# Batched graph layer on one core: row sums of even batches from one added row, tops' mean and columns on Pool

## The chip, the core and the metric

One core of a Trainium2 chip runs the whole program. The metric is the device time of one execution in microseconds (us). PE is TensorE (matmuls), DVE is VectorE, ACT is ScalarE, POOL is GpSimd ("Pool" in the names of the change), SP is SyncE, whose queue issues all transfers.

## The reference

For each of 32 batches, x is a matrix of S = 256 rows (features) and N = 1024 columns (nodes):

```python
h = jnp.maximum(_layernorm(x, axis=-1), 0.0)
x = x + _L0_gnn_ref(h, adj, L0_gnn_b1, adj, L0_gnn_b2)
...
fv = x.mean(axis=1)
nf = fv / jnp.linalg.norm(fv, axis=1, keepdims=True)
sim = nf[:, :, None] * nf[:, None, :]
_, idx = jax.lax.top_k(sim, kk + 1)
idx = idx[..., 1:]
...
h = x @ W.T + b
return jnp.einsum('bij,bjh->bih', adj / deg, h)
```

The graph has a special form. Where every entry of fv is positive, each node's neighbours are the same eight: the nodes that hold places 2 to 9 of fv. So every column of the mixed result is a sum over eight fixed columns plus the node's own column, and the layer becomes a product of the weights with h, with a bias for each batch, plus a correction of the eight columns themselves. What has to be found for each batch is the row fv (the sum of h over its 256 rows), its largest nine entries, and the columns of h at eight of them. A general path, skipped at run time when all entries are positive, handles the rest.

## The kernel before

The 256 rows of a batch lie on 128 partitions in two halves (c = 0 and 1), each 1024 columns wide. PE multiplies in a format that keeps fewer bits than float32, so an operand y is split: y_hi is y rounded to that format, y_lo = y - y_hi, and a product is w_lo y_hi + w_hi y_hi + w_hi y_lo. `h_f` is h in float32; `h_hi` and `h_lo` are its parts, and `h_lo` lies in the place of `h_f`, so that forming it destroys `h_f`. `r_f`, `r_hi`, `r_lo` are the same for the first layer's result r.

**The row fv.** `sums` multiplies a selecting matrix `pick_row` with the rows that have to be added, 512 columns a matmul. For a batch these are h_hi of both halves and one row of 1024 that holds the sum of both h_lo (`lo_sum`, added by DVE in `sum_low`): three rows, six matmuls. The first four batches use both h_lo directly, eight matmuls. Then ACT copies fv out of PSUM (`copy_sums`, into `sim`) and counts its signs (`count_positive`), DVE finds the largest (`top_first`, `top_drop`, `top_rest`, `top_next`, `top_find`, `top_clamp`; the last writes `idx`), and POOL reads the eight indices and adds the two parts of the eight columns of h into `cols` (`gather`).

**The small product.** `top_product` multiplies the gathered columns of this pair, and the correction columns of the pair before, with the weights. From it come the bias of the first layer (`small_vectors`, `relu_bias`) and the correction `delta` of the eight columns (`copy_delta`), which POOL subtracts in `fix_tops`. The correction columns are made by `fix` on DVE (r's sum minus the tops' sum, times a constant, plus `r8_rest`) and `fix_cols` on ACT.

**Order.** Batches go in pairs. Each engine has an order of work for a pair, `pair(s)`, written out by hand, and an order for the opening (batches 0 to 3). Nothing else schedules: an engine works through its list and waits on semaphores (`wait_ge`) that others raise (`then_inc`). `s.k` is the first batch of the pair and the number after `s` is an offset to it: `low_h(s, 3, 0)` is half 0 of batch k + 3. Pairs run from k = 2 to k = 30; the even batches 4 to 30, fourteen of them, belong to the pairs 2 to 28. In one pair PE makes the first product of batch k, the second of batch k - 1, the sums of batches k + 2 and k + 3, the first product of k + 1 and the second of k; each product has two halves m of 12 matmuls. DVE makes layer norm's statistics (`bn`, `bn_end`, `variance`, `shift`), some `h_lo` (`low_h`), all `r_lo` (`low_r`), the row sums' low part, the search for the largest, and the residual (`out_half`, which also frees the PSUM half that the first product of two batches later writes). ACT makes `norm_h`, `high_h`, `relu_half`, `high_r`. POOL makes the other `h_lo`, the power -1/2 (`power`), `gather`, `fix_tops` and `keep_flag`. x of a batch stays in one of eight slots of `x_sb`; after POOL has fixed the tops of batch b, SP's queue stores the slot and then loads batch b + 8 into it:

```python
sp.wait_ge(q["fixed"], turn * XS + (i + 1))
sp.dma_start(out_dram[...], x_sb[:, i]).then_inc(x_stored[i], 16)
sp.wait_ge(x_stored[i], turn * 16 + 16)
sp.dma_start(x_sb[:, i], x_dram[...]).then_inc(x_loaded[i], 16)
```

`out_first(s)` at the end of DVE's list is `out_half(s, 0, 0)`, for which PE's next pair waits before its first matmul. In the opening PE also runs small filler matmuls (`keep_busy`).

## Time and profile before

| | |
|---|---|
| time, median of 3 runs | 443.42 us (443.27 to 443.97) |
| the profiled execution | 443.83 us |
| its span, first to last instruction | 442.0 us |
| busy: PE / DVE / ACT / POOL | 427.5 / 407.8 / 351.7 / 192.2 us |
| mean granted TensorE clock | 0.988 |
| moved by transfers | 67.75 MB, 153 GB/s over the span |

The span is what the profile sees; 1.8 us of the execution lie around it. A busy time is the sum of an engine's instructions, the share of the span says how full the engine is on average, and a wait shows only in the order of its instructions.

### The profile page before, as it was taken

What the parts mean: (1) busy time and instruction counts of PE and PEld (TensorE: products, weight loads), DVE (VectorE), ACT (ScalarE), POOL (GpSimd) and SP (SyncE); (2) the same over time, 40 slices, a digit from 0 to 9 for tenths busy, and PEclk for the clock granted to TensorE, in tenths of its full rate; (3) what the DMA queues carried; (4) which work ended last, traced back from release to release, by engine and by line L of the source; (5) the groups of instructions that cost most, each with busy time, mean ns of one, the idle gap of its engine ahead of it and who ended that gap; (6) DMA issues with size and microseconds to landing.
All of it is one profiled execution on the core that took longest, in us unless ns stands there. A gap on an engine that the chain in (4) does not pass through costs nothing.

```text
span 442.0 us, 7913 instructions
## 1 busy us (share of the span) xinstructions
PE 427.5 (97%) x2022; PEld 342.2 (77%) x2022; DVE 407.8 (92%) x690; ACT 351.7 (80%) x689; POOL 192.2 (43%) x582
## 2 busy tenths in 40 slices
PE   6798999999999999999999999999999999999996
PEld 6386778688787878878787887878788787878884
DVE  6989999999999999999999999999999999878454
ACT  3699978879798897979799797969979796994550
POOL 1243453625545452544554353464445346443112
PEclk9599999999999999999999999999999999999999
DMA  8910025264372627245270725427162632212225
GB/s 318 411 62 2 1 92 195 96 212 170 122 260 95 199 88 285 95 172 208 95 270 28 271 95 205 175 96 283 42 246 92 234 147 96 96 76 116 96 95 195
DMA packets 18346, 67.75 MB, mean 153 GB/s; under 512 B 1424, under 2 KB 1808, under 8 KB 18320
## 3 DMA queue, kind: packets, MB, share of 16 engines
q1 hardware_dynamic: 18320, 67.44, 41.5%
q8 instruction: 11, 0.18, 0.2%
q14 instruction: 15, 0.12, 0.1%
HBM read 33.88 MB, written 33.55 MB: 153 GB/s over the span
## 4 chain that ended last, share of the span: by engine, by line
PE 80%; DVE 9%; DMA 4%; issue 4%; ACT 2%; POOL 0%; DVEq 0%; POOLq 0%; SPq 0%; ACTq 0%
PE ps_main L1032 68%; PE ps_fv L1126 9%; DVE stats L721 3%; PE ps_top L1103 3%; DMA x_sb<-x_in 2%; DMA out<-x_sb 1%; DVE h_lo L809 1%; ACT h_f L413 1%; DVE lo_sum L828 1%; ACT h_hi L423 1%; PE ps_main L1043 1%; PE ps_fv L1032 1%; DVE found L698 1%; DVE sim_rest L687 1%; DVE top L693 1%
## 5 line engine op out<-in xcount | busy, mean ns | idle before, releaser
L472 ACT ACTIVATE r_f<-ps_main,relu_bias 128x1024 f32<-128x1024 f32 x64 | 71.3, 1114 | 51.3 <-PE ps_main L1032 46.1
L573 POOL TENSOR_TENSOR h_lo<-h_f,h_hi 128x1024 fp32r<-128x1024 f32 x30 | 76.6, 2553 | 63.4 <-ACT h_hi L423 63.2
L797 DVE SCALAR_TENSOR_TENSOR x_sb<-ps_main,bias,x_sb 128x1024 f32<-128x1024 f32 x62 | 78.9, 1274 | 7.5 <-PE ps_main L1032 6.1
L413 ACT ACTIVATE h_f<-x_sb,neg_mr,rstd 128x1024 f32<-128x1024 f32 x64 | 78.9, 1235 | 8.2 <-DVE neg_mr L740 8.2
L817 DVE SCALAR_TENSOR_TENSOR r_lo<-r_f,r,r_hi 128x1024 fp32r<-128x1024 f32 x64 | 81.9, 1279 | 0.5 <-ACT r_hi L482 0.3
L721 DVE BATCH_NORM_STATS2 stats<-x_sb 128x6 f32<-128x512 f32 x128 | 79.0, 676 | 2.8 <-DMA x_sb<-x_in 2.8
L1032 PE MATMUL ps_main<-h_hi,w_lo 128*128 128x512 f32 x256 | 80.4, 395 | 0.7 <-DVE x_sb L797 0.7
L1032 PE MATMUL ps_main<-h_hi,w_hi 128*128 128x512 f32 x256 | 79.2, 391 | 0.0
L600 POOL TENSOR_TENSOR cols<-h_hi,h_lo 128x2 f32 x256 | 41.3, 203 | 83.2 <-issue 48.5
L1032 PE MATMUL ps_main<-r_hi,w_lo 128*128 128x512 f32 x248 | 76.9, 391 | 0.0
L1032 PE MATMUL ps_main<-r_hi,w_hi 128*128 128x512 f32 x248 | 76.5, 390 | 0.0
L482 ACT ACTIVATE r_hi<-r_f,r 128x1024 fp32r<-128x1024 f32 x64 | 73.0, 1140 | 0.1
L1032 PE MATMUL ps_main<-h_lo,w_hi 128*128 128x512 f32 x256 | 68.6, 390 | 0.0
L619 POOL TENSOR_TENSOR x_sb<-x_sb,delta 128x2 f32 x256 | 55.0, 256 | 28.3 <-DVE x_sb L797 12.2
L1032 PE MATMUL ps_main<-r_lo,w_hi 128*128 128x512 f32 x248 | 66.5, 390 | 0.0
L423 ACT ACTIVATE h_hi<-h_f 128x1024 fp32r<-128x1024 f32 x63 | 64.9, 1053 | 0.5
L1032 PEld LDWEIGHTS ps_main<-h_lo,w_hi 128*128 128x128 f32 x256 | 48.1, 188 | 10.3
L1032 PEld LDWEIGHTS ps_main<-h_hi,w_hi 128*128 128x128 f32 x256 | 48.0, 188 | 10.2
L1032 PEld LDWEIGHTS ps_main<-r_hi,w_lo 128*128 128x128 f32 x248 | 46.4, 188 | 10.8 <-ACT r_f L472 0.4
L1032 PEld LDWEIGHTS ps_main<-h_hi,w_lo 128*128 128x128 f32 x256 | 46.8, 188 | 10.1 <-DVE x_sb L797 1.1
L1032 PEld LDWEIGHTS ps_main<-r_hi,w_hi 128*128 128x128 f32 x248 | 46.5, 188 | 10.0
L1032 PEld LDWEIGHTS ps_main<-r_lo,w_hi 128*128 128x128 f32 x248 | 46.5, 188 | 10.0 <-DVE r_lo L817 0.2
(79 smaller groups left out, 492.6 us busy)
## 6 DMA issues: line engine op xcount, KB each, us to landing
x_sb<-x_in SPq DMA_DIRECT2D x30, 1024.0 KB, 5.1
out<-x_sb SPq DMA_DIRECT2D x30, 1024.0 KB, 4.3
x_sb<-x_in SPq DMA_DIRECT2D x4, 512.0 KB, 4.8
out<-x_sb SPq DMA_DIRECT2D x3, 512.0 KB, 2.7
out<-x_sb SPq DMA_DIRECT2D x2, 256.0 KB, 3.1
w_t<-w_t_in SPq DMA_DIRECT2D x1, 256.0 KB, 8.2
ident<-ident_in SPq DMA_DIRECT2D x1, 64.0 KB, 16.9
bias<-b_in SPq DMA_DIRECT2D x2, 1.0 KB, 7.8
```

The costliest lines, as they stand in the source:

```text
L413: nc.scalar.activation(h_f[:, bb % HS, c], x_sb[:, bb % XS, c], ACT.Relu, bias=neg_mr[:, g, e, c:c + 1], scale=rstd[:, g, e, c:c + 1], acc ...
L423: nc.scalar.activation(h_hi[:, bb % HS, c], h_f[:, bb % HS, c], ACT.Copy).then_inc(q["h_hi_ready"], 1)
L472: nc.scalar.activation(r_f[:, e, m], ps_main[:, m * N:(m + 1) * N], ACT.Relu, bias=relu_bias[:, g, m, e:e + 1], scale=1.0 / DEG ** 2, accu ...
L482: nc.scalar.activation(r_hi[:, e, c], r_f[:, e, c], ACT.Identity, bias=r8[:, g, c, e:e + 1], scale=1.0).then_inc(q["r_hi_ready"], 1)
L573: nc.gpsimd.tensor_tensor(h_lo[:, bb % HS, c], h_f[:, bb % HS, c], h_hi[:, bb % HS, c].bitcast(F32), ALU.subtract).then_inc(q["h_lo_pool"], 1)
L600: last = nc.gpsimd.tensor_tensor(cols[:, g, :, e, t:t + 1], h_hi[:, sl, :, bass.ds(v, 1)].bitcast(F32), h_lo[:, sl, :, bass.ds(v, 1)].bitc ...
L619: last = nc.gpsimd.tensor_tensor(x_sb[:, i, :, bass.ds(v, 1)], x_sb[:, i, :, bass.ds(v, 1)], delta[:, after, :, e, t:t + 1], ALU.subtract)
L721: nc.vector.bn_stats(stats[:, e, c, j, :], x_sb[:, i, c, j * HALF:(j + 1) * HALF]).then_inc(q["bn_done"], 1)
L797: nc.vector.scalar_tensor_tensor(out=part, in0=half, scalar=bias2[:, m:m + 1], in1=part, op0=ALU.add, op1=ALU.add).then_inc(q["out_done"], 1)
L817: nc.vector.scalar_tensor_tensor(out=r_lo[:, e, c], in0=r_f[:, e, c], scalar=r8[:, g, c, e:e + 1], in1=r_hi[:, e, c].bitcast(F32), op0=ALU ...
L1032: last = nc.tensor.matmul(space[:, nh * HALF:(nh + 1) * HALF], w[:, c, m * P:(m + 1) * P], y[:, c, nh * HALF:(nh + 1) * HALF], start=(n == ...
L1126: last = nc.tensor.matmul(ps_fv[0:ROWS, nh * HALF:(nh + 1) * HALF], pick_row[:, e, :], y[:, nh * HALF:(nh + 1) * HALF], start=(e == 0 and ...
```

## The change

For an even batch from batch 4 on, POOL adds the two halves of h in float32 (`sum_h`, into `s_f`), ACT rounds the sum (`high_s`, into `s_hi`), and DVE takes the difference (`sum_low`, into `s_lo`, in the place of `s_f`). `sums` then multiplies two rows instead of three: four matmuls instead of six. Odd batches stay as they were. Since `h_lo` overwrites `h_f`, the `low_h` of an even batch now waits for `s_made`. The room for `s_hi` comes from `sim_rest` and `sign_of`: the search now replaces the largest entry in `sim` itself, and the count of signs runs in `sim` after it. `fix` and `fix_cols` become four instructions on POOL, `fix`, for both batches of the pair at once. The orders of DVE, ACT and POOL are rewritten, in the pair and in the opening; PE's order of products stays. The diff, cut to its core:

```diff
-        sim_rest = sb("sim_rest", [P, N + TOP])
-        lo_sum = [sb("lo_sum0", [P, N], F32R), None]
-        lo_sum[1], row_a = shared("lo_sum1", "row_a", [P, N])
-        sign_of = sb("sign_of", [P, N], mybir.dt.bfloat16)
+        s_hi, sim_rest = shared("s_hi", "sim_rest", [P, N + TOP])
+        s_lo0, s_f0 = shared("s_lo0", "s_f0", [P, N])
+        s_lo1, row_a = shared("s_lo1", "row_a", [P, N])
+        s_lo, s_f = [s_lo0, s_lo1], [s_f0, row_a]
...
-                    act.wait_ge(q["fv_copied"], s.pair(off, plus=1))
-                    nc.scalar.activation(sign_of[0:2, :], sim[0:2, 0:N], ACT.Sign,
+                    act.wait_ge(q["top_steps"], s.pair(off, 5, 5))
+                    nc.scalar.activation(sim[0:2, 0:N], sim[0:2, 0:N], ACT.Sign,
...
-            def fix_cols(s, off):
-
-                if not s.has(off, B):
-                    return
-                e, after = (s.k + off) % 2, ((s.k + off) // 2 + 1) % PAIRS
-                act.wait_ge(q["rho_ready"], s.val(1, off, 1))
-                for c in range(C):
-                    nc.scalar.activation(cols[:, after, c, e, FIX:], relu_top[:, e, c], ACT.Identity,
-                                         bias=minus_rho[:, e, c:c + 1], scale=1.0).then_inc(q["fix_ready"], 1)
+            def high_s(s, off):
+                if not s.has(off, B):
+                    return
+                e = (s.k + off) % 2
+                act.wait_ge(q["s_made"], s.pair(off, plus=-1))
+                act.wait_ge(q["fv_ready"], s.pair(off - 2, plus=1))
+                nc.scalar.activation(s_hi[:, 0:N], s_f[e][:], ACT.Copy).then_inc(q["s_hi_ready"], 1)
...
                 norm_h(s, 3, 0)
                 norm_h(s, 3, 1)
                 high_h(s, 3, 0)
+                high_s(s, 2)
+                high_h(s, 3, 1)
                 relu_half(s, 0, 0)
-                high_h(s, 3, 1)
+                relu_half(s, 0, 1)
                 small_r8(s, 0)
-                relu_half(s, 0, 1)
                 count_positive(s, 0)
                 high_r(s, 0, 0)
+                copy_sums(s, 2)
+                high_r(s, 0, 1)
                 relu_tops(s, 0)
-                copy_sums(s, 2)
+                norm_h(s, 4, 0)
+                norm_h(s, 4, 1)
+                relu_half(s, 1, 0)
                 relu_tops(s, 1)
-                high_r(s, 0, 1)
-                relu_half(s, 1, 0)
-                norm_h(s, 4, 0)
                 high_r(s, 1, 0)
                 relu_half(s, 1, 1)
-                norm_h(s, 4, 1)
-                fix_cols(s, 0)
-                fix_cols(s, 1)
+                high_r(s, 1, 1)
                 high_h(s, 4, 0)
                 high_h(s, 4, 1)
-                high_r(s, 1, 1)
...
+                if s.has(off - HS, B) and bb % 2 == 0:
+                    pool.wait_ge(q["s_made"], s.pair(off, plus=-1))
...
+            def sum_h(s, off):
+                if not s.has(off, B):
+                    return
+                e, sl = (s.k + off) % 2, (s.k + off) % HS
+                pool.wait_ge(q["h_made"], s.val(C, off, C))
+                pool.wait_ge(q["fv_ready"], s.pair(off - 2, plus=1))
+                nc.gpsimd.tensor_tensor(s_f[e][:], h_f[:, sl, 0], h_f[:, sl, 1], ALU.add).then_inc(q["s_made"], 1)
+
+            def fix(s):
+                if not s.has(0, B):
+                    return
+                g, after = s.k // 2 % 2, (s.k // 2 + 1) % PAIRS
+                pool.wait_ge(q["r_made"], s.val(C, 1, C))
+                pool.wait_ge(q["top_relued"], s.val(C, 1, C))
+                nc.gpsimd.tensor_tensor(r_rest[:], r_sum[:], top_sum[:], ALU.subtract).then_inc(q["fix_steps"], 1)
+                pool.wait_ge(q["fix_steps"], s.pair(0, 2, 1))
+                nc.gpsimd.tensor_tensor(r_part[:], r_rest[:], part[:], ALU.mult).then_inc(q["fix_steps"], 1)
+                pool.wait_ge(q["fix_steps"], s.pair(0, 2, 2))
+                pool.wait_ge(q["rest_ready"], s.pair(0, C, C))
+                nc.gpsimd.tensor_tensor(rho[:], r_part[:], r8_rest[:, g].rearrange("p c e -> p e c"), ALU.subtract
+                                        ).then_inc(q["rho_ready"], 1)
+                pool.wait_ge(q["rho_ready"], s.pair(0, plus=1))
+                nc.gpsimd.tensor_tensor(cols[:, after, :, :, FIX:], relu_top[:].rearrange("p e c t -> p c e t"),
+                                        rho[:].rearrange("p e c -> p c e").unsqueeze(3).to_broadcast([P, C, 2, TOP]),
+                                        ALU.subtract).then_inc(q["fix_ready"], 1)
...
+                pool.wait_ge(q["h_lo_vec"], s.val(1, off + 1, 1))
+                pool.wait_ge(q["h_lo_pool"], s.val(1, off + 1, 1))
...
                 low_h(s, 2, 0)
                 low_h(s, 3, 1)
                 fix_tops(s, -2)
+                power(s, 4)
                 keep_flag(s, 0)
-                power(s, 4)
                 fix_tops(s, -1)
+                sum_h(s, 4)
                 gather(s, 2)
+                fix(s)
...
                 low_h(two, 2, 0)
                 gather(one, 2)
                 low_h(two, 3, 1)
+                power(two, 4)
+                sum_h(two, 4)
                 keep_flag(two, 0)
-                power(two, 4)
                 gather(two, 2)
+                fix(two)
...
-                    nc.vector.match_replace(out=sim_rest[0:2], in_to_replace=drop1[0:2], in_values=sim[0:2],
-                                            imm_value=-3.0).then_inc(q["top_steps"], 1)
+                    nc.vector.match_replace(out=sim[0:2], in_to_replace=drop1[0:2], in_values=sim[0:2],
+                                            imm_value=-2.0).then_inc(q["top_steps"], 1)
...
-                dve.wait_ge(q["h_lo_pool"], s.val(1, off, 1))
-                dve.wait_ge(q["h_lo_vec"], s.val(1, off, 1))
-                dve.wait_ge(q["fv_ready"], s.pair(off - 2, plus=1))
-                nc.vector.tensor_tensor(lo_sum[e][:], h_lo[:, sl, 0].bitcast(F32), h_lo[:, sl, 1].bitcast(F32),
-                                        ALU.add).then_inc(q["lo_summed"], 1)
+                if e == 1:
+                    dve.wait_ge(q["h_lo_pool"], s.val(1, off, 1))
+                    dve.wait_ge(q["h_lo_vec"], s.val(1, off, 1))
+                    dve.wait_ge(q["fv_ready"], s.pair(off - 2, plus=1))
+                    nc.vector.tensor_tensor(s_lo[e][:], h_lo[:, sl, 0].bitcast(F32), h_lo[:, sl, 1].bitcast(F32),
+                                            ALU.add).then_inc(q["lo_summed"], 1)
+                    return
+                dve.wait_ge(q["s_hi_ready"], s.pair(off, plus=-1))
+                nc.vector.tensor_tensor(s_lo[e][:], s_f[e][:], s_hi[:, 0:N].bitcast(F32), ALU.subtract
+                                        ).then_inc(q["lo_summed"], 1)
...
                 bn(zero, 4, 1)
                 bn_end(zero, 4)
                 first_variance(0)
+                first_shift(0)
                 bn(zero, 5, 0)
-                first_shift(0)
                 bn(zero, 5, 1)
                 bn_end(zero, 5)
+                first_low(0, 0)
                 first_variance(1)
-                first_low(0, 0)
                 first_high(0, 1)
+                bn(one, 4, 0)
                 first_shift(1)
-                bn(one, 4, 0)
                 bias_parts()
+                bn(one, 4, 1)
                 first_low(0, 1)
-                bn(one, 4, 1)
+                bn_end(one, 4)
                 first_low(1, 0)
-                bn_end(one, 4)
+                bn(one, 5, 0)
+                first_variance(2)
                 first_low(1, 1)
-                first_variance(2)
-                bn(one, 5, 0)
                 bn(one, 5, 1)
+                bn(two, 4, 0)
                 first_shift(2)
                 top_first(one, 2)
                 bn_end(one, 5)
                 top_drop(one, 2)
                 first_variance(3)
                 top_rest(one, 2)
+                first_shift(3)
                 top_next(one, 2)
                 top_find(one, 2)
-                first_shift(3)
                 top_clamp(one, 2)
                 low_h(two, 2, 1)
-                bn(two, 4, 0)
                 bn(two, 4, 1)
+                low_h(two, 3, 0)
+                sum_top(two, 0)
...
             def pair(s):
                 bn(s, 4, 1)
                 sum_top(s, 0)
+                low_r(s, -1, 1)
+                bn_end(s, 4)
                 out_half(s, -2, 1)
-                bn_end(s, 4)
-                low_r(s, -1, 1)
                 small_vectors(s, 0)
+                copy_delta(s, 0)
+                low_h(s, 3, 0)
                 low_h(s, 2, 1)
-                low_h(s, 3, 0)
-                sum_low(s, 2)
-                copy_delta(s, 0)
                 bn(s, 5, 0)
                 bn(s, 5, 1)
+                sum_low(s, 2)
                 sum_low(s, 3)
+                bn_end(s, 5)
                 out_half(s, -1, 0)
+                variance(s, 4)
                 low_r(s, 0, 0)
-                bn_end(s, 5)
                 top_first(s, 2)
-                variance(s, 4)
+                shift(s, 4)
                 top_drop(s, 2)
                 out_half(s, -1, 1)
+                least_flag(s)
                 top_rest(s, 2)
-                shift(s, 4)
-                least_flag(s)
+                low_r(s, 0, 1)
                 top_next(s, 2)
-                fix(s, 0)
                 top_find(s, 2)
-                low_r(s, 0, 1)
                 top_clamp(s, 2)
                 low_r(s, 1, 0)
-                fix(s, 1)
+                last_delta(s)
+                bn(s, 6, 0)
                 out_first(s)
-                bn(s, 6, 0)
-                last_delta(s)
...
-                pe.wait_ge(q["h_hi_ready"], s.val(C, off, C))
                 summed = s.has(off - HS, B)
-                rows = [h_hi[:, sl, c] for c in range(C)]
-                rows += [lo_sum[e][:]] if summed else [h_lo[:, sl, c] for c in range(C)]
+                if summed and e == 0:
+                    pe.wait_ge(q["s_hi_ready"], s.pair(off, plus=-1))
+                else:
+                    pe.wait_ge(q["h_hi_ready"], s.val(C, off, C))
+                rows = [s_hi[:, 0:N]] if summed and e == 0 else [h_hi[:, sl, c] for c in range(C)]
+                rows += [s_lo[e][:]] if summed else [h_lo[:, sl, c] for c in range(C)]
                 for n, y in enumerate(rows):
-                    if n == C and summed:
-                        pe.wait_ge(q["lo_summed"], s.val(1, off, -LOOP0 - 1))
-                    elif n == C:
+                    if summed and n == len(rows) - 1:
+                        pe.wait_ge(q["lo_summed"], s.val(1, off, 1 - HS))```

Where the rewritten orders put the work, at three places. Each piece is the list of one engine in program order, without times; a row is the source line, the operation, and what it writes and reads.

DVE in the steady pair, before, from the last index instruction (`top_clamp`) over the end of the pair's list into the next pair:

```order
L704 TENSOR_SCALAR idx<-found 2x8
...
L817 SCALAR_TENSOR_TENSOR r_lo<-r_f,r,r_hi 128x1024
...
L797 SCALAR_TENSOR_TENSOR x_sb<-ps_main,bias,x_sb 128x1024
...
L721 BN_STATS stats<-x_sb 128x6 x4
L836 TENSOR_REDUCE cols<-cols 128x4
L797 SCALAR_TENSOR_TENSOR x_sb<-ps_main,bias,x_sb 128x1024
...
L728 BN_AGGR mv<-stats 128x2 x2
L817 SCALAR_TENSOR_TENSOR r_lo<-r_f,r,r_hi 128x1024
L846 SCALAR_TENSOR_TENSOR relu_bias<-ps_top,b_ninth 128x4
L809 TENSOR_TENSOR h_lo<-h_f,h_hi 128x1024
```

The same stretch of DVE's list now:

```order
L736 TENSOR_SCALAR idx<-found 2x8
...
L836 SCALAR_TENSOR_TENSOR r_lo<-r_f,r,r_hi 128x1024
...
L753 BN_STATS stats<-x_sb 128x6 x2
L814 SCALAR_TENSOR_TENSOR x_sb<-ps_main,bias,x_sb 128x1024
L753 BN_STATS stats<-x_sb 128x6 x2
L860 TENSOR_REDUCE cols<-cols 128x4
...
L836 SCALAR_TENSOR_TENSOR r_lo<-r_f,r,r_hi 128x1024
...
L760 BN_AGGR mv<-stats 128x2 x2
L814 SCALAR_TENSOR_TENSOR x_sb<-ps_main,bias,x_sb 128x1024
L870 SCALAR_TENSOR_TENSOR relu_bias<-ps_top,b_ninth 128x4
L886 COPY delta<-ps_top 128x16 x2
...
L828 TENSOR_TENSOR h_lo<-h_f,h_hi 128x1024 x2
```

The second r_lo of the stretch (`low_r(s, -1, 1)`) has moved ahead of a residual half and of the statistics' aggregate; `out_first` and the first statistics have changed places.

POOL now, from the end of `gather` over the end of the pair's list to the two h_lo that open the next:

```order
L628 TENSOR_TENSOR cols<-h_hi,h_lo 128x2
L590 TENSOR_TENSOR r_rest<-r_sum,top_sum 128x4
L592 TENSOR_TENSOR r_part<-r_rest,part 128x4
L595 TENSOR_TENSOR rho<-r_part,r_rest 128x4
L598 TENSOR_TENSOR cols<-relu_top,rho 128x4x8
...
L573 TENSOR_TENSOR h_lo<-h_f,h_hi 128x1024
...
L573 TENSOR_TENSOR h_lo<-h_f,h_hi 128x1024
```

Before, the last gathered column was followed by the two h_lo directly; the four rows between are new.

DVE in the opening, before, around `first_shift(1)`, the neg_mr of batch 1 for which ACT waits:

```order
L728 BN_AGGR mv<-stats 128x2 x2
L734 TENSOR_SCALAR var_eps<-mv 128x2
L909 TENSOR_TENSOR h_lo<-h_f,h_hi 128x1024
L904 CAST h_hi<-h_f 128x1024
L740 SCALAR_TENSOR_TENSOR neg_mr<-mv,rstd 128x2
L721 BN_STATS stats<-x_sb 128x6 x2
```

And now:

```order
L760 BN_AGGR mv<-stats 128x2 x2
L933 TENSOR_TENSOR h_lo<-h_f,h_hi 128x1024
L766 TENSOR_SCALAR var_eps<-mv 128x2
L928 CAST h_hi<-h_f 128x1024
L753 BN_STATS stats<-x_sb 128x6 x2
L772 SCALAR_TENSOR_TENSOR neg_mr<-mv,rstd 128x2
```

The statistics of batch 2's first half now stand ahead of neg_mr.

## Rows read from the trace of the kernel before

**Rows 1.** The page: busy time of each engine, share of the span.

```profile
PE 427.5 (97%) x2022; PEld 342.2 (77%) x2022; DVE 407.8 (92%) x690; ACT 351.7 (80%) x689; POOL 192.2 (43%) x582
```

**Rows 2.** Windows: length, busy time by engine, granted clock, transfers' share, GB/s.

```profile
100.00:150.00 50.00, 50.00 (x229) 40.27 (x228) 49.52 (x83) 42.46 (x87) 24.47 (x72) 1.00 0.49 174
```

**Rows 3.** The chain that ended last, in order of time: start, us, what.

```profile
68.98 6.48 DMA x_sb<-x_in
...
88.77 16.34 PE ps_main L1032 x72
...
111.50 2.78 PE ps_fv L1126 x12
```

**Rows 4.** Timeline of DVE in one steady pair: start, us, instruction, shapes.

```profile
201.89 1.27 DVE L797 SCALAR_TENSOR_TENSOR x_sb<-ps_main,bias,x_sb 128x1024 f32<-128x1024 f32 x1
...
220.52 1.21 DVE L687 MATCH_REPLACE8 sim_rest<-drop,sim 2x1032 f32<-2x1032 f32 x1
...
221.87 1.22 DVE L693 MAX8 top<-sim_rest 2x8 f32<-2x1024 f32 x1
...
223.47 1.21 DVE L698 FIND_INDEX8 found<-top,sim_rest 2x8 uint32<-2x1024 f32 x1
224.60 1.25 DVE L817 SCALAR_TENSOR_TENSOR r_lo<-r_f,r,r_hi 128x1024 fp32r<-128x1024 f32 x1
225.79 0.15 DVE L704 TENSOR_SCALAR idx<-found 2x8 uint32<-2x8 uint32 x1
225.86 1.27 DVE L817 SCALAR_TENSOR_TENSOR r_lo<-r_f,r,r_hi 128x1024 fp32r<-128x1024 f32 x1
...
227.33 1.28 DVE L797 SCALAR_TENSOR_TENSOR x_sb<-ps_main,bias,x_sb 128x1024 f32<-128x1024 f32 x1
```

**Rows 5.** Timeline of DVE in the opening: the search with nothing between.

```profile
26.62 1.22 DVE L693 MAX8 top<-sim_rest 2x8 f32<-2x1024 f32 x1
...
28.07 1.21 DVE L698 FIND_INDEX8 found<-top,sim_rest 2x8 uint32<-2x1024 f32 x1
...
29.42 0.16 DVE L704 TENSOR_SCALAR idx<-found 2x8 uint32<-2x8 uint32 x1
```

**Rows 6.** Timelines of POOL and DVE where both work at once.

```profile
50.86 2.39 POOL L573 TENSOR_TENSOR h_lo<-h_f,h_hi 128x1024 fp32r<-128x1024 f32 x1
52.47 1.87 DVE L817 SCALAR_TENSOR_TENSOR r_lo<-r_f,r,r_hi 128x1024 fp32r<-128x1024 f32 x1
...
83.16 1.21 DVE L828 TENSOR_TENSOR lo_sum<-h_lo 128x1024 fp32r<-128x1024 f32 x1
83.31 3.33 POOL L573 TENSOR_TENSOR h_lo<-h_f,h_hi 128x1024 fp32r<-128x1024 f32 x1 [3.50 <-ACT h_hi L423]
...
206.93 1.23 DVE L817 SCALAR_TENSOR_TENSOR r_lo<-r_f,r,r_hi 128x1024 fp32r<-128x1024 f32 x1
```

**Rows 7.** Timelines of POOL and DVE where one pair passes into the next.

```profile
228.55 1.25 POOL L600 TENSOR_TENSOR cols<-h_hi,h_lo 128x2 f32 x8 [0.30 <-issue]
229.76 2.40 POOL L573 TENSOR_TENSOR h_lo<-h_f,h_hi 128x1024 fp32r<-128x1024 f32 x1
...
232.38 1.23 DVE L817 SCALAR_TENSOR_TENSOR r_lo<-r_f,r,r_hi 128x1024 fp32r<-128x1024 f32 x1
```

**Rows 8.** Timelines of the opening: neg_mr of batch 1 (DVE), second gather (POOL).

```profile
13.12 0.15 DVE L740 SCALAR_TENSOR_TENSOR neg_mr<-mv,rstd 128x2 f32<-128x2 f32 x1
...
32.20 1.25 POOL L600 TENSOR_TENSOR cols<-h_hi,h_lo 128x2 f32 x8 [0.29 <-issue]
```

**Rows 9.** Timelines of POOL, DVE and PE: slot 0's fix and reload, pair k = 30.

```profile
60.04 2.25 POOL L619 TENSOR_TENSOR x_sb<-x_sb,delta 128x2 f32 x8
...
75.57 2.47 DVE L721 BATCH_NORM_STATS2 stats<-x_sb 128x6 f32<-128x512 f32 x4 [0.41 <-DMA x_sb<-x_in]
...
408.54 0.62 PE L1032 MATMUL ps_main<-h_hi,w_lo 128*128 128x512 f32 x2
```

87 lines of the change are left out of this document (41 added, 46 removed).

## The prediction

> **What bounds the kernel now.** The page's first part [rows 1] shows PE and DVE nearly full, ACT with 442.0 - 351.7 = 90 us free and POOL with 250 us free. Shares are averages, so I went to the windows next: from 100 to 150 us PE is busy 50.00 of 50 us at the full clock, and DVE 49.52 [rows 2]. The chain of waits [rows 3] then says which of the two ends last: from 88.77 us it runs through PE alone, a round of 111.50 + 2.78 - 88.77 = 25.51 us for each pair, of which the twelve row-sum matmuls are 2.78. Last I followed DVE through one pair [rows 4]: from one residual half to the same one a pair later 227.33 - 201.89 = 25.44 us, without a gap. So PE sets the pace, and DVE has 0.07 us of slack a round. What PE saves is had only as far as DVE becomes shorter too.
>
> **PE.** Two of twelve row-sum matmuls go: 2 x 2.78 / 12 = 0.46 us in each of 14 rounds, 6.5 us, and PE's round becomes 25.05 us.
>
> **DVE without collisions.** The same large instructions stay; a subtraction takes the place of an addition of the same shape. `fix` goes. Between the second maximum and the index search it made 223.47 - 221.87 = 1.60 us; without anything between, the opening shows 28.07 - 26.62 = 1.45 [rows 4, 5]: -0.15. Behind the last r_lo, 227.33 - 225.86 = 1.47 becomes a bare r_lo, 225.79 - 224.60 = 1.19: -0.28. The neg_mr between the replacement and the second maximum moves into an earlier wait: 221.87 - 220.52 = 1.35 becomes 224.60 - 223.47 = 1.13: -0.22. Against this, the index now follows its search directly, 29.42 - 28.07 = 1.35 in place of 1.13, +0.22, and the variance no longer hides in a wait, +0.07 as for the index row. Sum -0.36: a round of 25.08 us, as long as PE's.
>
> **DVE against POOL.** Rows 6 show what the change meets. An r_lo of DVE, which reads two tensors from SBUF, takes 1.23 us alone and 1.87 when POOL's h_lo began before it and runs to 50.86 + 2.39 = 53.25: it was held 0.64 of the 0.78 us of overlap. The other way round, POOL's h_lo takes 3.33 us where DVE's sum of low parts began 0.15 us ahead of it: held 0.94 us. Statistics, residual halves and maxima, with one SBUF tensor, run beside POOL at their usual length. So whichever of two such instructions comes second waits for the first, less some 0.14 us.
>
> The Trainium skill, "SBUF — State Buffer", section "Who interferes with whom", states it as a rule: a DVE instruction with two SBUF inputs contends with a GpSimd instruction that reads SBUF, the pair of ports is held for a whole instruction, and the later one blocks fully. These rows agree but for the 0.14 us; with the full overlap in place of the rows' the wait below would be 0.8 us a round, and the sum 1.7 us more.
>
> Now the place. POOL's gather starts off DVE's index and ends, with h_lo behind it, 229.76 - 225.79 = 3.97 us after it; DVE's r_lo of the pair before came 232.38 - 225.79 = 6.59 us after it, when that h_lo was through [rows 4, 7]. In the new order r_lo stands behind one r_lo, two halves of statistics, a residual half and the column sum: 0.07 + 4 x 1.19 + 0.09 = 4.9 us after the index. On POOL the four new `fix` instructions come first. No row shows them: not below a gathered column each, 1.25 / 8 = 0.16 us, and each waits for the one before, so I take 0.25 and POOL's h_lo is asked for 4.97 us after the index, just behind r_lo. It gets the ports when r_lo ends (4.9 + 1.1) and `fix`'s last piece is written, at 6.15, and holds them 2.25 us, to 8.4. DVE's next two-input instruction, the h_lo of the odd batch, now comes at 7.73 (aggregate 0.19, residual half 1.2, bias and delta 0.24 behind r_lo). It waits 0.67 us, and everything on DVE behind it, with the next index, comes later, so the wait returns each round. DVE's round: 25.08 + 0.67 = 25.75 us, against 25.51 of PE now. Bounds: 0 if POOL's reads fit between, 2.25 if POOL's h_lo gets in ahead of r_lo (then r_lo is held for all of it). I take 0.67, nearest to the 0.64 of rows 6.
>
> **The opening.** Batch 1's neg_mr started at 13.12 [rows 8]; it now stands behind one more half of statistics, and its variance behind an h_lo: some 1.3 us later. ACT waits for it, so h of batch 1, the row fv of the first pair, the search and the first gather inherit 1.3. The h_lo of batch 3 now comes before the column sum, in the middle of the second gather (32.20 before), and by rows 6 holds it for 0.8: the small product of the first pair is 2.1 late. In pair 2, `high_s` stands before the last `high_h` on ACT (+1.0), and POOL's fix of batch 0, which began at 60.04 and took 2.25 [rows 9], meets both row-sum instructions, which now follow each other, for 1.1 more; of the 2.1 I count 0.85 as left there (an estimate, since ACT makes the h parts of batch 5 in its own order, not behind the small product): a fix that ends 2.95 us later, at 65.25. Slot 0's store and load take what they took, 68.98 + 6.48 - 62.29 = 13.2 us [rows 3, 9]: batch 8 lands at 78.45. The wait of DVE for it, 0.41 us before, is on the path, and the statistics of that half now stand before `out_first`: 78.45 + 1.2 + 1.25 = 80.9 is when PE may begin pair 4.
>
> **The sum.** Pair 30 began on PE at 408.54 [rows 9]. Now 80.9 + 13 x 25.75 = 415.65, 7.1 us later. In the tail the last small product waits for `fix` on POOL, 4 x 0.25 in place of four short ACT pieces: +0.2. The profiled execution's 443.83 becomes 451.1; it stood 0.41 above the median of the runs, so the median becomes 450.7, 1.6% slower.
>
> **What hides at nothing.** `high_s`, an ACT pass of 1.0 us a round, lies in ACT's 90 us [rows 1]; without that cover 14 us. `sum_h`, 2.4 us as an h_lo, lies in POOL's 250 us, between the fix of the tops and the next index, while DVE searches with one tensor; if it ran past the index the gather behind it would slip, and with it the small product PE waits for. The power moves ahead of the flag, and both fixes of the tops are still released by the same residual halves and stand ahead of the index: within a later round SP's stores start as before.
>
> **Rivals.**
> *Faster: the collision does not bite.* If `fix` is short or the ports are passed over in the gaps, DVE's round is 25.08. With batch 0's fix 1.2 earlier too, pair 4 begins at 79.7 and pair 30 at 79.7 + 13 x 25.08 = 405.7: 443.83 - 2.8 + 0.2, a median of 440.8. With no loss in the opening either it is 443.42 - 6.5 = 436.9. For it: DVE's r_lo were held at 52.47 only in the first rounds and had fallen to 1.23 by 206.93 [rows 6], so an order can settle. Against: there DVE had slack and POOL's h_lo ended where r_lo began; now the gap of 2.6 us between POOL's end and the next two-input work is filled. It decides at a wait of about 0.1 us a round ((408.34 - 80.9) / 13 = 25.19).
> *Much slower: POOL comes first.* If POOL's h_lo gets the ports ahead of r_lo, or its second h_lo between DVE's two, which now stand side by side, DVE loses another 1.6 to 2.25 us a round: 13 x 1.6 = 21 more, 471, up to 480. The Trainium skill's rule above, by which the first to issue gets the ports, speaks for this one. Against: `fix` has to be under 0.24 us an instruction, or POOL has to win a change between two instructions of DVE.
> *No change.* A wait of 0.2 to 0.3 us and an opening that loses 2.5 us give 443: the saving of PE is spent, no more.
>
> **Chances.** Forecast, a wait of 0.3 to 0.9: 0.40, by itself 446 to 455. Much slower 0.14; faster 0.34; no change 0.12. Within 0.2% (0.9 us) a measurement of this kernel cannot tell a change. Range 439 to 459: it leaves out the much slower case and the best of the faster one.
>
> **What would show it.** PE's matmuls in a round: 0.46 us fewer, 10 row sums. PE: waits at the first product's second half or at the sums, on DVE, where there were none. DVE's h_lo (first of two) at 1.9 us instead of 1.2, once a round, beside a POOL h_lo; r_lo at 3.4 if POOL wins. neg_mr of batch 1 at 14.4, the reload's statistics at 78 to 79. I am wrong if `fix` and h_lo on POOL end before r_lo, or DVE's round is under 25.2.

## The result and the profile after

| | before | after |
|---|---|---|
| median, runs on the same chip | 443.70 us (443.27 to 444.46, 4 runs) | 501.07 us (500.83 to 502.07, 4 runs) |
| ratio, 95% interval | | 1.1295 (1.1272 to 1.1319) |
| the profiled execution, its span | 443.83, 442.0 us | 502.07, 500.2 us |

The kernel became 12.95% slower; 450.7 had been forecast, in a range up to 459. The page's first line answers [rows 1]: PE has 28 matmuls fewer, POOL is busy 117 us longer, and DVE, with 64 instructions fewer, 38 us longer.

```profile
PE 447.2 (89%) x1994; PEld 346.2 (69%) x1994; DVE 445.6 (89%) x626; ACT 356.3 (71%) x639; POOL 309.3 (62%) x661
```

A busy time that grows while the work shrinks is waiting inside instructions. The groups by line say in which (columns behind the bar: busy us in all, mean ns of one, idle before). In the kernel before, DVE's h_lo stood so:

```profile
L809 DVE TENSOR_TENSOR h_lo<-h_f,h_hi 128x1024 fp32r<-128x1024 f32 x30 | 35.9, 1215 | 0.0
```

and after the change:

```profile
L828 DVE TENSOR_TENSOR h_lo<-h_f,h_hi 128x1024 fp32r<-128x1024 f32 x30 | 68.2, 2310 | 0.1
L736 DVE TENSOR_SCALAR idx<-found 2x8 uint32<-2x8 uint32 x16 | 10.6, 660 | 2.4
```

The same 30 instructions of the same shape take 32 us more. One round of the changed kernel shows where. These are its lists of DVE, POOL and PE (start us, us, instruction, and in brackets the idle time before it and what ended it):

```profile
233.24 0.16 DVE L870 SCALAR_TENSOR_TENSOR relu_bias<-ps_top,b_ninth 128x4 f32<-128x4 f32 x1 [0.29 <-PE ps_top L1131]
...
233.48 5.28 DVE L828 TENSOR_TENSOR h_lo<-h_f,h_hi 128x1024 fp32r<-128x1024 f32 x2
238.69 2.46 DVE L753 BATCH_NORM_STATS2 stats<-x_sb 128x6 f32<-128x512 f32 x4
241.07 1.20 DVE L852 TENSOR_TENSOR s_lo<-s_f,s_hi 128x1024 fp32r<-128x1024 f32 x1
...
248.77 1.28 DVE L814 SCALAR_TENSOR_TENSOR x_sb<-ps_main,bias,x_sb 128x1024 f32<-128x1024 f32 x1 [1.16 <-PE ps_main L1052]
...
255.15 0.77 DVE L736 TENSOR_SCALAR idx<-found 2x8 uint32<-2x8 uint32 x1
```

```profile
231.95 5.73 POOL L573 TENSOR_TENSOR h_lo<-h_f,h_hi 128x1024 fp32r<-128x1024 f32 x2
...
253.50 2.40 POOL L582 TENSOR_TENSOR s_f<-h_f 128x1024 f32<-128x1024 f32 x1
...
260.76 1.26 POOL L595 TENSOR_TENSOR rho<-r_part,r_rest 128x4 f32<-128x4 f32 x1
```

```profile
238.59 0.63 PE L1157 MATMUL ps_fv<-s_hi,pick_row 128*66 128x512 f32 x2
242.32 0.68 PE L1157 MATMUL ps_fv<-s_lo,pick_row 128*66 128x512 f32 x2 [3.10 <-DVE s_lo L852]
```

POOL's two h_lo run back to back, 231.95 to 237.68, and DVE's two stand in the middle of them. From the start of DVE's pair to the statistics behind it are 238.69 - 233.48 = 5.21 us. A pair that met nothing stands in the same trace:

```profile
173.27 2.35 DVE L828 TENSOR_TENSOR h_lo<-h_f,h_hi 128x1024 fp32r<-128x1024 f32 x2
175.54 2.46 DVE L753 BATCH_NORM_STATS2 stats<-x_sb 128x6 f32<-128x512 f32 x4
```

There the same way is 175.54 - 173.27 = 2.27 us, so the pair lost 2.94 us. That POOL's second h_lo is ready so early is new. In the kernel before, POOL's h_lo waited for ACT's h_hi (last column: idle time in all, then what ended most of it); in the changed one ACT makes the h_hi of the odd batch's second half ahead of `relu_half`, and the wait is gone (the experiment with ACT's last h_hi tests this). Before, then after:

```profile
L573 POOL TENSOR_TENSOR h_lo<-h_f,h_hi 128x1024 fp32r<-128x1024 f32 x30 | 76.6, 2553 | 63.4 <-ACT h_hi L423 63.2
```

```profile
L573 POOL TENSOR_TENSOR h_lo<-h_f,h_hi 128x1024 fp32r<-128x1024 f32 x30 | 85.9, 2884 | 7.8 <-issue 5.5
```

The index instruction, 2x8 numbers, takes 0.77 us where it took 0.15 [rows 4]: POOL's sum runs until 255.90, and the index ends with it, at 255.92. With DVE late, s_lo is late, PE waits 3.10 us for it, and behind that wait the granted clock falls (columns: stretch, its length, busy us and instructions of PE, PEld, DVE, ACT, POOL, granted clock, transfers' share, GB/s):

```profile
242.00:244.00 2.00, 1.68 (x7) 1.02 (x8) 2.00 (x5) 0.00 (x0) 0.00 (x0) 0.91 0.77 301
244.00:246.00 2.00, 2.00 (x7) 1.44 (x6) 2.00 (x3) 1.05 (x2) 1.10 (x1) 0.50 0.04 12
246.00:248.00 2.00, 2.00 (x8) 1.64 (x7) 1.43 (x4) 2.00 (x6) 1.03 (x2) 0.74 1.01 416
```

0.50 is the lower level, 1.2 GHz. The product behind the sums comes late by it, and DVE waits 1.16 us for the half of PSUM that it reads. From index to index (224.79 to 255.15) this round takes 30.36 us, against 25.51 on PE before [rows 3]. With the forecast's own 25.08 for DVE without collisions: 25.08 + 2.94 (the pair) + 0.63 (index) + 1.16 (residual half) + 0.29 (bias, for PE's small product) = 30.10; a wait of 0.17 for the row fv and 0.09 not assigned remain. Over the whole kernel PE waits like this (us in total, times, longest):

```profile
PE ps_fv L1157 <- DVE s_lo L852: 36.5, 13, 3.2
```

The ends, which answer [rows 8, 9]:

```profile
14.16 0.14 DVE L772 SCALAR_TENSOR_TENSOR neg_mr<-mv,rstd 128x2 f32<-128x2 f32 x1
...
60.32 3.23 POOL L647 TENSOR_TENSOR x_sb<-x_sb,delta 128x2 f32 x8
...
77.55 0.72 PE L1052 MATMUL ps_main<-h_hi,w_lo 128*128 128x512 f32 x2 [0.26 <-DVE x_sb L814]
...
466.59 0.61 PE L1052 MATMUL ps_main<-h_hi,w_lo 128*128 128x512 f32 x2
```

PE begins pair 4 at 77.55 (75.77 before: 1.78 later) and pair 30 at 466.59. That is (466.59 - 77.55) / 13 = 29.93 us a round against (408.54 - 75.77) / 13 = 25.60, together 56.3 us; the tail is 33.61 against 33.46. 1.78 + 56.3 + 0.15 = 58.2, the difference of the spans. The loss is in the rounds.

### The profile page after: what moved, and what is told of

Its sections match the earlier page's. It is cut to its first block and busy times, and to the rows that moved or that the text cites. A ratio compares the mean times of both kernels' runs of the same rounds, so it can differ in the third digit from the quotient of the medians.

```text
span 500.2 us, 7946 instructions
## 1 busy us (share of the span) xinstructions
PE 447.2 (89%) x1994; PEld 346.2 (69%) x1994; DVE 445.6 (89%) x626; ACT 356.3 (71%) x639; POOL 309.3 (62%) x661
## 5 line engine op out<-in xcount | busy, mean ns | idle before, releaser
L647 POOL TENSOR_TENSOR x_sb<-x_sb,delta 128x2 f32 x256 | 86.3, 375 | 51.9 <-issue 36.2
L573 POOL TENSOR_TENSOR h_lo<-h_f,h_hi 128x1024 fp32r<-128x1024 f32 x30 | 85.9, 2884 | 7.8 <-issue 5.5
L814 DVE SCALAR_TENSOR_TENSOR x_sb<-ps_main,bias,x_sb 128x1024 f32<-128x1024 f32 x62 | 77.4, 1250 | 14.7 <-PE ps_main L1052 13.6
L836 DVE SCALAR_TENSOR_TENSOR r_lo<-r_f,r,r_hi 128x1024 fp32r<-128x1024 f32 x64 | 81.2, 1269 | 2.8 <-issue 1.7
L1052 PE MATMUL ps_main<-h_hi,w_lo 128*128 128x512 f32 x256 | 82.0, 402 | 1.6 <-DVE x_sb L814 1.2
L1052 PE MATMUL ps_main<-r_hi,w_lo 128*128 128x512 f32 x248 | 81.9, 413 | 0.8 <-ACT r_f L472 0.8
L753 DVE BATCH_NORM_STATS2 stats<-x_sb 128x6 f32<-128x512 f32 x128 | 79.9, 672 | 2.3 <-DMA x_sb<-x_in 2.3
L1052 PE MATMUL ps_main<-h_hi,w_hi 128*128 128x512 f32 x256 | 79.4, 391 | 0.0
L1052 PE MATMUL ps_main<-r_hi,w_hi 128*128 128x512 f32 x248 | 79.3, 402 | 0.0
L1052 PE MATMUL ps_main<-h_lo,w_hi 128*128 128x512 f32 x256 | 68.6, 390 | 0.0
L828 DVE TENSOR_TENSOR h_lo<-h_f,h_hi 128x1024 fp32r<-128x1024 f32 x30 | 68.2, 2310 | 0.1
L1052 PE MATMUL ps_main<-r_lo,w_hi 128*128 128x512 f32 x248 | 66.7, 390 | 0.0
L393 ACT ACTIVATE sim<-ps_fv 2x1024 f32<-2x1024 f32 x16 | 16.2, 1014 | 69.0 <-PE ps_fv L1157 69.0
L425 ACT ACTIVATE h_hi<-h_f 128x1024 fp32r<-128x1024 f32 x63 | 64.5, 1044 | 0.2
L628 POOL TENSOR_TENSOR cols<-h_hi,h_lo 128x2 f32 x256 | 42.3, 207 | 31.9 <-issue 29.3
L615 POOL TENSOR_TENSOR rstd<-var_eps,minus_half 128x4 f32<-128x4 f32 x14 | 26.9, 1923 | 54.5 <-DVE var_eps L782 54.5
L1052 PEld LDWEIGHTS ps_main<-r_hi,w_lo 128*128 128x128 f32 x248 | 50.5, 205 | 14.4 <-issue 2.7
L1052 PEld LDWEIGHTS ps_main<-r_hi,w_hi 128*128 128x128 f32 x248 | 49.1, 198 | 11.0
L1052 PEld LDWEIGHTS ps_main<-h_hi,w_lo 128*128 128x128 f32 x256 | 45.8, 188 | 15.5 <-issue 5.4
```

The lines of the kernel that those rows point to most:

```text
L425: nc.scalar.activation(h_hi[:, bb % HS, c], h_f[:, bb % HS, c], ACT.Copy).then_inc(q["h_hi_ready"], 1)
L573: nc.gpsimd.tensor_tensor(h_lo[:, bb % HS, c], h_f[:, bb % HS, c], h_hi[:, bb % HS, c].bitcast(F32), ALU.subtract).then_inc(q["h_lo_pool"], 1)
L628: last = nc.gpsimd.tensor_tensor(cols[:, g, :, e, t:t + 1], h_hi[:, sl, :, bass.ds(v, 1)].bitcast(F32), h_lo[:, sl, :, bass.ds(v, 1)].bitc ...
L647: last = nc.gpsimd.tensor_tensor(x_sb[:, i, :, bass.ds(v, 1)], x_sb[:, i, :, bass.ds(v, 1)], delta[:, after, :, e, t:t + 1], ALU.subtract)
L753: nc.vector.bn_stats(stats[:, e, c, j, :], x_sb[:, i, c, j * HALF:(j + 1) * HALF]).then_inc(q["bn_done"], 1)
L814: nc.vector.scalar_tensor_tensor(out=part, in0=half, scalar=bias2[:, m:m + 1], in1=part, op0=ALU.add, op1=ALU.add).then_inc(q["out_done"], 1)
```

## The experiments

The theory: POOL's three large instructions (two h_lo, the sum) and DVE's instructions with two SBUF inputs shut each other out; the costliest place is POOL's second h_lo between DVE's two, and what PE and its clock add follows from it. The rivals: the new way of the sum (POOL, ACT, DVE, PE in turn) is late by itself; POOL's four new instructions are the price; the fall of the clock is what multiplies the loss.

| kernel | median, us | ratio to before, 95% interval |
|---|---|---|
| changed kernel | 501.07 | 1.1295 (1.1272 to 1.1319) |
| statistics between DVE's two h_lo | 466.76 | 1.0508 (1.0472 to 1.0543) |
| POOL's second h_lo behind its first fix of the tops | 480.53 | 1.0825 (1.0792 to 1.0858) |
| filler on PE in its wait | 491.55 | 1.1070 (1.1044 to 1.1096) |
| ACT's h_hi back behind the relu halves | 498.58 | 1.1213 (1.1169 to 1.1257) |
| the first one, with the index freed | 467.45 | 1.0521 (1.0495 to 1.0547) |
| the first one, POOL's list cut elsewhere | 465.32 | 1.0486 (1.0467 to 1.0506) |
| lists without large collisions | 448.66 | 1.0105 (1.0088 to 1.0123) |
| the same, two places mended | 448.73 | 1.0104 (1.0086 to 1.0123) |
| before, with only the tops' part of the change | 458.96 | 1.0342 (1.0321 to 1.0363) |
| changed kernel without the tops' part | 527.01 | 1.1847 (1.1809 to 1.1884) |

**Statistics between DVE's two h_lo.**

```diff
                 low_h(s, 3, 0)
-                low_h(s, 2, 1)
                 bn(s, 5, 0)
                 bn(s, 5, 1)
+                low_h(s, 2, 1)
```

> Edit: in DVE's list for a pair the four statistics instructions of the odd batch stand between its two h_lo; nothing else changes. Theory: what the changed kernel loses is first of all POOL's second h_lo (2.4 us), which gets the ports between DVE's two adjacent h_lo; with 2.5 us of statistics there POOL's second runs beside them. DVE's h_lo instructions then take about 2.0 and 1.2 us in place of 5.2 together, s_lo comes 2 us earlier, PE's wait for it falls from 3.1 to about 1 us, and PE's clock falls less or not at all behind it. A round of 30.36 becomes 27.3 to 28.4, the time 458 to 474. Rival, the new chain: s_lo waits for POOL's sum, ACT's rounding and DVE in turn, so it is late whatever stands around it: PE's wait stays near 3 us and the time above 495. Rival, POOL has too much to do: its second h_lo is only moved into the next two-input instruction of DVE (s_lo), and the time stays within 490 to 501.

466.76 us: one move gives back 34.3 of the 57.4 us. DVE's list in a round, and POOL's beside it:

```profile
219.59 1.94 DVE L828 TENSOR_TENSOR h_lo<-h_f,h_hi 128x1024 fp32r<-128x1024 f32 x1
221.46 2.46 DVE L753 BATCH_NORM_STATS2 stats<-x_sb 128x6 f32<-128x512 f32 x4
223.84 1.20 DVE L828 TENSOR_TENSOR h_lo<-h_f,h_hi 128x1024 fp32r<-128x1024 f32 x1
```

```profile
218.07 5.73 POOL L573 TENSOR_TENSOR h_lo<-h_f,h_hi 128x1024 fp32r<-128x1024 f32 x2
```

POOL does exactly what it did, but its second h_lo now runs beside statistics. What is left is the wait of DVE's first h_lo, 221.46 - 219.59 - 1.13 = 0.74 us (1.13 is the step behind an h_lo that met nothing, 223.84 to 224.97). PE's wait falls to 0.90 and the granted clock stays at 1.00. The round adds up: 25.08 + 0.74 + 0.62 (index) + 0.29 (bias) = 26.73, and 237.64 - 210.90 is 26.74. The rival that the sum's way is late by itself falls with it: the way is the same.

**POOL's second h_lo later.**

```diff
                 low_h(s, 2, 0)
-                low_h(s, 3, 1)
                 fix_tops(s, -2)
+                low_h(s, 3, 1)
```

> Edit: POOL makes the first fix of the tops ahead of its second h_lo; DVE, ACT and PE keep the changed kernel's lists. Theory: the same collision taken away from POOL's side: its second h_lo is asked some 2.2 us later, when DVE's two are through, and runs beside the statistics. DVE's two h_lo take 3.2 us together, the time is 458 to 474, as with the statistics in between. Rival, the new chain: above 495. Rival, any delay on POOL is paid later (its power for rstd, its sum): the time stays within 485 to 501 with DVE or ACT waiting for POOL.

480.53 us, 20.5 faster but short of what was expected. Rows of DVE, then of POOL:

```profile
225.68 3.07 DVE L828 TENSOR_TENSOR h_lo<-h_f,h_hi 128x1024 fp32r<-128x1024 f32 x2
...
231.06 2.08 DVE L852 TENSOR_TENSOR s_lo<-s_f,s_hi 128x1024 fp32r<-128x1024 f32 x1
```

```profile
224.16 2.38 POOL L573 TENSOR_TENSOR h_lo<-h_f,h_hi 128x1024 fp32r<-128x1024 f32 x1
226.49 3.22 POOL L647 TENSOR_TENSOR x_sb<-x_sb,delta 128x2 f32 x8
229.67 2.39 POOL L573 TENSOR_TENSOR h_lo<-h_f,h_hi 128x1024 fp32r<-128x1024 f32 x1
```

The pair is rid of POOL's second h_lo, as expected, but the fix of the tops before it was itself held (3.22 in place of 2.25) and so the h_lo runs until 232.06, into s_lo: 2.08 us in place of 1.20. The collision moved on by one instruction.

**A filler on PE.**

```diff
+                    if summed and e == 0 and n == len(rows) - 1:
+                        keep_busy(45)
                     if summed and n == len(rows) - 1:
                         pe.wait_ge(q["lo_summed"], s.val(1, off, 1 - HS))
```

> Edit: 45 small filler matmuls (0.065 us each, 2.9 us) into an unused PSUM tile between the two rows of the even batch's sum, where PE waits 3.1 us for s_lo; nothing else changes, no result uses them. It prices what the lower clock behind that wait costs. Theory: DVE sets the round and the clock costs only what shows as DVE's wait for the residual's PSUM half, 1.16 us, and ACT's and DVE's small waits: the granted clock is 1.00 behind the sums, the time falls by at most 14 x 1.2 to 1.6 us, to 478 to 486. Rival, the clock is what multiplies the loss: the time falls below 470. Rival, DVE alone sets the round and the clock costs nothing: 497 to 502.

491.55 us: 9.5 us faster by matmuls whose result nothing uses. PE is busy through the wait, and the clock of the stretch in which it had been 0.50 is 1.00:

```profile
235.89 2.98 PE L1167 MATMUL ps_spare<-pick_row 128*66 128x132 f32 x45
239.13 0.68 PE L1159 MATMUL ps_fv<-s_lo,pick_row 128*66 128x512 f32 x2 [0.27 <-DVE s_lo L852]
```

```profile
242.00:244.00 2.00, 2.00 (x10) 1.65 (x9) 2.00 (x3) 1.77 (x6) 1.84 (x2) 1.00 0.75 279
```

DVE's wait for the residual half is gone from its list, its pair of h_lo still takes 5.27, and a round is 29.21. So the clock is a consequence that costs 9.5 us, under the 15 to 23 expected; the rival that it is the main loss is out.

**ACT's last h_hi back.**

```diff
                 high_s(s, 2)
-                high_h(s, 3, 1)
                 relu_half(s, 0, 0)
                 relu_half(s, 0, 1)
+                high_h(s, 3, 1)
```

> Edit: ACT's h_hi of the odd batch's second half goes back behind both relu halves, where it stood behind one of them before the change; nothing else changes. Theory: in the kernel before it was this h_hi that held POOL's second h_lo back until DVE's two were done; put back, POOL's second h_lo starts behind DVE's pair and runs beside the statistics: DVE's two h_lo take 3.2 us, the time is 458 to 474. Rival, ACT's place is of no weight, since POOL would get between DVE's two in any case or the new chain is what is late: above 490.

498.58 us, which is not clearly better, as the two intervals overlap: the expectation failed, though its first half came true. DVE, then POOL:

```profile
234.45 3.07 DVE L828 TENSOR_TENSOR h_lo<-h_f,h_hi 128x1024 fp32r<-128x1024 f32 x2
...
239.83 2.95 DVE L852 TENSOR_TENSOR s_lo<-s_f,s_hi 128x1024 fp32r<-128x1024 f32 x1
```

```profile
239.33 2.37 POOL L573 TENSOR_TENSOR h_lo<-h_f,h_hi 128x1024 fp32r<-128x1024 f32 x1 [4.02 <-ACT h_hi L425]
```

ACT does hold POOL's second h_lo back until DVE's pair is through (3.07 in place of 5.28). But ACT makes it only after the second relu half, at 239.3, and there the h_lo takes 1.75 us from s_lo, which PE waits for.

**The index freed**, on top of the first one.

```diff
                 keep_flag(s, 0)
-                fix_tops(s, -1)
                 sum_h(s, 4)
+                fix_tops(s, -1)
                 gather(s, 2)
...
+                low_r(s, 0, 1)
                 top_rest(s, 2)
-                low_r(s, 0, 1)
                 top_next(s, 2)
```

> Edit: on top of the kernel with statistics between DVE's two h_lo (466.8 us), POOL's sum of the two halves stands ahead of its second fix of the tops, and DVE's r_lo of the even batch's second half stands ahead of the replacement in the search, so that POOL's sum runs beside DVE's search alone. Theory: the index instruction (2x8 numbers, 0.15 us before the change, 0.78 now) was held by POOL's sum; it falls back to 0.15, DVE's round from 26.73 to 26.1, the time to 455 to 461. Rival, the index instruction was only slow by itself or its end was not on the path: 464 to 468. Rival, POOL's later fix of the tops makes the gather late: above 468.

467.45 us, no gain: the index is back at its length, and the time is spent again. DVE's rows:

```profile
220.22 0.16 DVE L870 SCALAR_TENSOR_TENSOR relu_bias<-ps_top,b_ninth 128x4 f32<-128x4 f32 x1 [0.56 <-PE ps_top L1131]
...
234.60 1.21 DVE L719 MATCH_REPLACE8 sim<-drop,sim 2x1032 f32<-2x1032 f32 x1
235.95 1.22 DVE L725 MAX8 top<-sim 2x8 f32<-2x1024 f32 x1
...
238.74 0.16 DVE L736 TENSOR_SCALAR idx<-found 2x8 uint32<-2x8 uint32 x1
```

That the index had been held by POOL's sum is shown: without the sum beside it it takes 0.16. Of the 0.62 us, 0.22 go to the gap between the replacement and the maximum that reads its result (1.35 from start to start; 1.13 when r_lo stood between), and 0.27 to a longer wait for PE's small product, whose columns POOL finishes no earlier. Rounds away from the loop's turns, but for the last, are 26.61 to 26.83, about 0.1 shorter than without this edit (26.72 to 27.08); one round at a turn is 31.48 in place of 30.07, and the thirteen together come to the same 354.7 us.

**POOL's list cut elsewhere**, on top of the first one.

```diff
-                low_h(s, 2, 0)
-                low_h(s, 3, 1)
                 fix_tops(s, -2)
...
                 gather(s, 2)
                 fix(s)
+                low_h(s, 4, 0)
+                low_h(s, 5, 1)
```

> Edit: on top of the kernel with statistics between DVE's two h_lo (466.8 us), POOL's list is cut at another place: its two h_lo stand at the end of a pair's list instead of the head of the next one; the sequence of instructions on POOL is the same but for the point where its loop turns. Theory: at the pairs 10 and 18, where the loop turns, POOL stood idle for 2.8 us between its last column instruction and its h_lo, which moved the collision to s_lo (3.4 us in place of 1.2) and made these two rounds 30.0 in place of 26.7; with the h_lo ahead of the turn the gap falls behind them, where nothing waits, and all rounds are 26.7: 459 to 462. Rival, those two rounds are long for another reason (a transfer, PE): 465 to 468.

465.32 us. The two long rounds are gone, 183.45 - 156.39 = 27.06 and 290.73 - 263.66 = 27.07 from index to index in place of 30.1 and 30.0, and a mean round is 26.77 in place of 27.29. The expected 5 to 8 us did not show, because the opening lost 2.84 us (first index of a pair at 76.19 in place of 73.35). Of these, 2.2 were lost by a hair. First the kernel without this edit, DVE and POOL, then with it:

```profile
52.43 1.27 DVE L836 SCALAR_TENSOR_TENSOR r_lo<-r_f,r,r_hi 128x1024 fp32r<-128x1024 f32 x1
```

```profile
52.50 3.44 POOL L573 TENSOR_TENSOR h_lo<-h_f,h_hi 128x1024 fp32r<-128x1024 f32 x1
```

```profile
51.79 3.46 DVE L838 SCALAR_TENSOR_TENSOR r_lo<-r_f,r,r_hi 128x1024 fp32r<-128x1024 f32 x1
```

```profile
51.78 2.38 POOL L573 TENSOR_TENSOR h_lo<-h_f,h_hi 128x1024 fp32r<-128x1024 f32 x1
```

Where DVE was 0.07 us ahead, POOL was held 1.0 us; where POOL was 0.01 us ahead, DVE was held 2.2. The medians differ by 1.4 us only, and their intervals overlap, while the profiled executions differ by 3.8 (467.61 and 463.81): the shorter rounds are shown, a gain in the time is not.

**Lists without large collisions.** The same instructions as in the changed kernel, in another order. POOL's list of a pair comes first, DVE's behind it:

```diff
-                low_h(s, 2, 0)
-                low_h(s, 3, 1)
                 fix_tops(s, -2)
...
+                sum_h(s, 4)
                 fix_tops(s, -1)
-                sum_h(s, 4)
                 gather(s, 2)
                 fix(s)
+                low_h(s, 4, 0)
+                low_h(s, 5, 1)
...
+                out_half(s, -2, 1)
+                sum_top(s, 0)
                 bn(s, 4, 1)
-                sum_top(s, 0)
-                low_r(s, -1, 1)
                 bn_end(s, 4)
-                out_half(s, -2, 1)
...
                 low_h(s, 3, 0)
-                low_h(s, 2, 1)
                 bn(s, 5, 0)
                 bn(s, 5, 1)
                 sum_low(s, 2)
                 sum_low(s, 3)
+                low_h(s, 2, 1)
...
+                low_r(s, 0, 1)
                 top_rest(s, 2)
-                low_r(s, 0, 1)
...
                 low_r(s, 1, 0)
+                low_r(s, 1, 1)
                 last_delta(s)
+                out_first(s)
                 bn(s, 6, 0)
-                out_first(s)
```

> Edit: the change's computation whole, with lists in which no two-input instruction of DVE stands where POOL's three large ones (two h_lo and the sum) are due. DVE makes both r_lo of the odd batch side by side behind the index, then the first residual half, four halves of statistics and two more residual halves' worth of one-input work, then one h_lo, statistics, both s_lo, the other h_lo last; POOL makes its h_lo at the end of a pair's list instead of the head of the next, and its sum as in the run with the index freed. Theory: without collisions DVE's round is 25.1 to 25.4 and PE does not wait for s_lo (s_lo before 250.7 on the scale where PE asks at 251.0); with pair 4 beginning at 77.6 and a tail of 33.6 the time is 77.6 + 13 x 25.1 to 25.4 + 33.6 + 0.9 = 438 to 443, and, if one collision of 0.5 us is left, to 449. Rival, POOL's and ACT's added work or the longer way of the sum is the price: above 455.

448.66 us, 52.4 faster than the changed kernel with all of its computation, and 1.05% slower than before. That is above the theory's 438 to 443, though within the 449 it allowed for one small collision. DVE in a round:

```profile
229.67 0.16 DVE L738 TENSOR_SCALAR idx<-found 2x8 uint32<-2x8 uint32 x1
229.75 2.46 DVE L838 SCALAR_TENSOR_TENSOR r_lo<-r_f,r,r_hi 128x1024 fp32r<-128x1024 f32 x2
...
237.64 1.37 DVE L830 TENSOR_TENSOR h_lo<-h_f,h_hi 128x1024 fp32r<-128x1024 f32 x1
```

The round is 255.37 - 229.67 = 25.70: the 25.08 of the forecast, 0.22 for the gap in the search, 0.15 for an aggregate that now stands directly behind its statistics, 0.19 for the first h_lo. In the rounds PE waits at no row sum and for 0.38 us at the first residual half, as it is the faster engine now. Of the 5.9 us between the two profiled executions (449.71 and 443.83), 1.7 are in the opening (first index at 74.08 against 72.36), 3.1 in the thirteen rounds (25.77 against 25.54 on average) and 1.1 behind the last index.

**Two places mended** in that kernel.

```diff
-                bn_end(s, 4)
                 small_vectors(s, 0)
                 copy_delta(s, 0)
+                bn_end(s, 4)
...
                 low_r(s, 1, 0)
+                out_first(s)
                 low_r(s, 1, 1)
                 last_delta(s)
-                out_first(s)
```

> Edit: the kernel without large collisions (448.7 us) with two places of DVE's list changed: the first residual half stands between the two r_lo behind the index, so that PE's pair begins 1.2 us earlier, and the bias and the delta stand ahead of the aggregate of the statistics, which had waited 0.15 us for the statistics it stood behind. Theory: DVE's own list sets the round now, 25.68 us with no wait for PE; only the 0.15 comes off, and a little more of POOL's h_lo meets DVE's: a round of 25.5 to 25.7, 446 to 449. Rival, it was PE's wait of 0.38 us for the first residual half that set the round: 25.3, 443 to 445.

448.73 us, as the theory had it: the wait of PE was not the bound. The 0.15 us came off, and DVE's first h_lo took 1.50 in place of 1.37. The round that was 25.70 is 25.63, but the mean of the thirteen is 25.84 against 25.77, above the 25.5 to 25.7 expected: nothing was won.

**Only the tops' part, in the kernel before.**

```diff
                 gather(s, 2)
+                fix(s)
...
-                fix(s, 0)
                 top_find(s, 2)
...
-                fix(s, 1)
                 out_first(s)
...
-                fix_cols(s, 0)
-                fix_cols(s, 1)
```

> Edit: the kernel before with the second part of the change alone: the tops' mean and columns as four instructions on POOL behind the gather, none on DVE and ACT; the row sums stay six matmuls an even batch and all lists stay in the order of before. Theory: POOL's first h_lo is asked 0.9 us later (4.9 us after the index) and still runs when DVE's r_lo comes, 6.3 us after the index; r_lo takes 2.0 us in place of 1.23, DVE's round is 25.4 - 0.4 + 0.8 = 25.8 against PE's 25.5, the time 446 to 451. Rival, DVE is relieved by 0.4 us and PE sets the round: 442.5 to 444.5, no change. Rival, POOL's second h_lo gets between DVE's two here too: above 455.

458.96 us. The mechanism is the one expected, in DVE's r_lo and POOL's first h_lo:

```profile
239.26 2.18 DVE L811 SCALAR_TENSOR_TENSOR r_lo<-r_f,r,r_hi 128x1024 fp32r<-128x1024 f32 x1
```

```profile
237.95 2.40 POOL L562 TENSOR_TENSOR h_lo<-h_f,h_hi 128x1024 fp32r<-128x1024 f32 x1
```

and behind the first two (26.8 and 26.5) the rounds are 25.4 to 26.2, with 25.8 expected. What was missed are the two turns of the loop, with rounds of 29.95 and 30.94, some 10 of the 15 us. POOL stands 4.48 us between its columns and its h_lo there, and DVE waits for it and is then held by it:

```profile
268.64 4.88 POOL L562 TENSOR_TENSOR h_lo<-h_f,h_hi 128x1024 fp32r<-128x1024 f32 x2 [4.48 <-issue]
```

```profile
271.22 3.39 DVE L822 TENSOR_TENSOR lo_sum<-h_lo 128x1024 fp32r<-128x1024 f32 x1 [2.28 <-POOL h_lo L562]
```

The time lies where the second rival was priced, but its collision did not happen: DVE's two h_lo, side by side here too, take 2.34 to 2.36 us. ACT's order is still the old one in this kernel, and POOL's h_lo wait 47.0 us for h_hi in all.

**The changed kernel without the tops' part**: `fix` is on DVE and `fix_cols` on ACT again.

```diff
                 gather(s, 2)
-                fix(s)
...
+                fix(s, 0)
                 top_find(s, 2)
                 top_clamp(s, 2)
                 low_r(s, 1, 0)
+                fix(s, 1)
...
                 high_r(s, 1, 1)
+                fix_cols(s, 0)
+                fix_cols(s, 1)
```

> Edit: the changed kernel with its second part undone: the tops' mean is made on DVE and its columns on ACT again, POOL makes no such instruction; sum, row sums and all other places in the lists stay the changed kernel's. Theory: it is where POOL's h_lo fall that costs, and they come 1.9 us earlier without these four instructions: the first now holds DVE's r_lo for 1.5 us (2.7 in place of 1.26) and the second holds DVE's first h_lo for about 0.5, while DVE's two h_lo no longer have one of POOL between them. The loss is 2.0 + 0.6 a round in place of 2.9 + 0.6, with 0.4 more of work on DVE: 485 to 496. Rival, the four instructions on POOL themselves are the cost: below 460. Rival, they cost nothing and move nothing: 499 to 503.

527.01 us, slower by 26 where 5 to 16 faster was expected. Taking POOL's four instructions out of this order thus gives nothing back, and the theory missed two things. DVE's small difference of sums (0.14 us in the same round where nothing holds it) has two SBUF inputs too and waited for the whole of POOL's sum:

```profile
236.69 2.48 DVE L793 TENSOR_TENSOR r_rest<-r_sum,top_sum 128x2 f32<-128x2 f32 x1
```

```profile
236.70 2.45 POOL L593 TENSOR_TENSOR s_f<-h_f 128x1024 f32<-128x1024 f32 x1
```

Rounds are 30.8 to 33.0 us but for the last. And ACT, which makes the columns ahead of the next h_hi, waited 35.2 us in all for DVE's part of them; how the rest divides between this and POOL's shifted h_lo was not separated.

## Why the prediction was wrong, step by step

The direction was right, the size was not: 451.1 against 502.07 for the profiled execution.

- **PE, 10 row sums.** Right: 28 matmuls fewer in fourteen rounds. The saving was never had, since PE did not set the round in any kernel with the sum on POOL.
- **DVE without collisions, 25.08.** Right: with the measured waits it gives 26.73 in the first experiment and 25.64 in the lists without large collisions, where 26.74 and 25.70 were measured.
- **DVE against POOL, a wait of 0.67 us a round: the step that failed.** The wait itself is there, 0.74 in the first experiment, but that it is so near is luck, as two errors offset each other. POOL's h_lo came 7.16 us after the index in place of 6.15, because the gather started 1.17 later (2.32 us after the index, 1.15 before; the held index is 0.62 of it). The wait for r_lo is the forecast's, though it fell on a `fix` instruction (1.0 us) and not on the h_lo. And DVE's h_lo came at 8.69 in place of 7.73, by the index and the wait for the bias. The step also stopped at POOL's first h_lo. The new order of ACT had taken away the wait that kept the second apart, so it stood ready behind the first and took the ports between DVE's two, 2.94 - 0.74 = 2.20 us more a round. This was the rival "much slower", priced at 1.6 to 2.25 for that collision and given 0.14, with the argument that POOL would have to win a change between two instructions of DVE. In 11 of the 14 pairs it won; the others are the first one and the two at the loop's turns, where POOL came later and s_lo was held instead (3.38 us). The rule of the Trainium skill that had been put behind it, "SBUF — State Buffer", section "Who interferes with whom", agrees: the second of two engines blocks for the whole instruction, and DVE's second h_lo did (5.28 us for the two in place of 2.35).
- **`sum_h` at nothing.** Wrong by 0.62 us a round: the search has one SBUF tensor, but the index instruction at its end was held. The same section counts tensor_scalar among the operations that can take the shared ports where their operands allow it, and this instruction is one; the trace agrees (0.77 against 0.15).
- **What a late s_lo costs.** Left out: PE waits 3.10, its clock falls to 0.50, and DVE waits for PE in turn; with the clock held, 9.5 us of the time go. With the index, 13 x 0.62 = 8 us, that is most of why the rival's 471 to 480 was too low as well.
- **The opening.** Over-sized. neg_mr of batch 1 came at 14.16 (14.4 forecast), but the fix of batch 0 ended at 63.55, not 65.25, the reload was not waited for, and pair 4 began at 77.55, not 80.9: 1.78 later than before.
- **The tail, +0.2.** Right: +0.15.

The signs named beforehand showed this at once: row sums waiting on DVE, and two h_lo of 5.28 where a first one of 1.9 had been forecast. r_lo of 3.4, the sign of the other form, appeared in none of the steady rounds.

## What to carry to other kernels

List the instructions of DVE with two SBUF tensors and those of POOL by the time at which they are ready, and treat both lists as one queue: two long ones of DVE side by side are a gap into which a waiting POOL instruction fits, so put work with one SBUF tensor between them. Adding work to the idle POOL is not free while DVE is nearly full: the sum and `fix`, 48 us of POOL where little holds them, cost 57 us in the changed kernel's order, and 5 us in the best order found. A collision that is moved lands on the next instruction of its kind, so move it only to where a stretch without them is as long as POOL's work.

## What the hardware showed that was not expected

- Which engine comes first is decided by hundredths of a microsecond and costs both ways: 0.01 us ahead, POOL's h_lo cost an r_lo 2.2 us; 0.07 us behind, the h_lo itself lost 1.0. At that distance the recorded starts do not tell which engine holds the ports: in the last experiment DVE's difference of sums is recorded 0.01 us ahead of POOL's sum and was the one held.
- Size is no protection: an instruction on 2x8 numbers was held 0.62 us and one on 128x2 for 2.34, each to the end of POOL's.
- Eight small POOL instructions in a row behind an h_lo cost DVE's pair nothing (3.07, the first wait alone), and were held themselves.
- Behind a wait of PE of 3.1 us the granted clock was 0.91, 0.50 and 0.74 in three stretches of 2 us; behind one of 0.90 it stayed at 1.00.
- With `fix` at the end of POOL's list, POOL stood 2.6 to 4.5 us where its loop turns; with the two h_lo behind `fix`, or in the kernel before, a round at a turn is longer by some 0.3 us at most (27.06 against 26.74; 25.77 against 25.5). Why is open.
